# Four of the sixteen inner FFN units of a product-phase tile moved from VectorE to ScalarE, on eight cores of a Trainium2

## Chip, cores and metric

The kernel runs on all eight cores of one Trainium2 chip. Each core works alone on two sequences of the batch, with no traffic between the cores. The metric is the device time in microseconds of the slowest core; lower is better. Core 3 was the slowest of the profiled execution, and all rows below are of it.

## What is computed

The input x is 16 x 4096 x 1024. The layer is a "macaron": half an FFN, an attention with additive pooling, half an FFN.

```
x = x + 0.5 * ffn(layernorm(x))
x = x + attn(layernorm(x))
x = x + 0.5 * ffn(layernorm(x))

ffn:  s = x @ Win + bin_                        # 1024 -> 64 channels m
      h = relu(s[..., None] * W1 + b1)          # 16 inner units per channel
      g = sum over h of (h * W2) + b2           # back to 64 channels
      out = g @ Wout + bout                     # 64 -> 1024
```

Both FFNs use the same weights. attn makes q and k by 1024 x 1024 weights, pools each with a softmax over the sequence, and applies Wt and a residual. The kernel folds a whole attention of one sequence into one matrix, m_s, once the two pooled vectors are known.

## The kernel before

A core takes its two sequences (si = 0, 1) one after the other. A sequence is 4096 tokens: NT = 8 tiles of TT = 512 tokens, and a tile is four blocks b of 128 tokens. x stays in SBUF in both orders (xT_s channels by tokens, xN_s tokens by channels). Each sequence has three phases.

- Phase A: per tile, projections to the FFN channels, layernorm statistics, the first half FFN, its sum into xN_s. Its FFN goes through `ffn_in`, `inner`, `ffn_sum` and `ffn_out` as in phase C.
- Phase B: the softmax poolings and the building of m_s, small dependent steps and one block of dense matmuls.
- Phase C, the product phase: for each block, `products` multiplies xT_s by m_s (two halves of 512 columns, L580 to L587). VectorE's `x2` adds that to xN_s (L983). Beside it runs the second FFN of the tile before, and `outputs` (L596) multiplies its result go_s by Wout. VectorE's `x3` (L1037) adds that to xN_s and writes the output slot ob_s, and SyncE stores it. While the first sequence is in phase C, GpSimd's queue loads the second sequence tile by tile behind `x3`.

There is no scheduler: each engine runs its own instruction list, in the order written, with semaphore waits between the engines. In phase C, step k of TensorE's list is: products of tile k block 0; outputs of tile k-2 block 1; `ffn_in` of tile k-1; products block 1; outputs block 2; products block 2; outputs block 3; `ffn_sum` of tile k-1; products block 3; outputs of tile k-1 block 0.

The second FFN of a tile f runs so. VectorE's `moments` (L992 to L1012) makes the statistics, ScalarE's `ln_exp` (L1093, L1096) the factor r2, and VectorE's `scaled` (L1023) writes st_s. TensorE turns it (L351), and ScalarE's `ffn_in` copies it with its bias to sT_s (L1103), 128 partitions x 256. VectorE's `inner` (L733) makes the units as max(s W1, -b1), from sT_s, into 12 buffers of h_s; so unit h of a tile uses the buffer of unit h-12 (mod 12), and units 12 to 15 wait until TensorE has consumed units 0 to 3 of the same tile (semaphore p_dg). TensorE's `ffn_sum` (L359) adds the sixteen units into a PSUM bank, one 256-column matmul each, with W2 on a diagonal as the weight. Since relu(a + b) = max(a, -b) + b, the sum lacks the b W2 terms; ScalarE's `ffn_out` (L1108, L1110) adds them as the constant kap_s while it writes go_s.

VectorE's list in step k of phase C is: `moments`, x2 block 0, `scaled`, x3 block 1, x2 block 1, x3 block 2, units 0 to 7, x2 block 2, x3 block 3, units 8 to 15, x2 block 3, x3 block 0 of the next tile. ScalarE's list is: `ln_exp`, the square (L1088) of block 0, `ffn_in`, the squares of blocks 1 and 2, `ffn_out`, the square of block 3. The squares give the sum of squares for the next `moments`.

The constant kap_s is made by VectorE at the start of the program (L660 to L670). ScalarE waits for it (v_const) ahead of its first copies out of PSUM (L1116).

Of the kernel before, what the change touches and what calls it, by code (L numbers as in the profile page):

```python
# [10 lines left out]
AF = mybir.ActivationFunctionType  # L11
ALU = mybir.AluOpType
AX = mybir.AxisListType
# [6 lines left out]
FI = 16  # L20
SEQ = 4096
TT = 512
NT = SEQ // TT
# [6 lines left out]
NHS = 12  # L30
# [9 lines left out]
def build_in(nseq, stk):  # L40
# [31 lines left out]
    def sbt(name, shape, dt=F32):  # L72
        return stk.enter_context(nc.sbuf_tensor(name, list(shape), dt))
# [21 lines left out]
    colb_s = sbt("colb_s", [128, 4, NCH], BF16)  # L95
    inner_s = sbt("inner_s", [128, 3, FI])
    nb1_s = sbt("nb1_s", [128, FI])
    kt_s = sbt("kt_s", [128, FI])
    chan_s = sbt("chan_s", [128, 2])
    kap_s = sbt("kap_s", [128, 2])  # L100
# [44 lines left out]
             "v_ones", "v_const", "v_wqab", "v_wmz", "p_mean", "v_win", "s_wm", "v_wm", "v_wqc",  # L145
             "p_weff", "v_weffx", "p_wefft", "v_weff", "p_wg", "v_wg", "p_y0", "v_y0",
             "p_pj", "v_pj", "v_t0", "v_var0", "s_ln0", "s_r0", "s_sq", "v_st", "p_tr", "s_sT",
             "v_h", "p_dg", "s_g", "p_wg1", "v_xw", "p_x1", "v_x1", "v_t1", "v_var1",
             "s_ln1", "s_r1", "s_ri", "v_sc", "p_rr", "s_rr",
             "v_pm", "p_tp", "v_mx", "v_mc", "v_nb", "v_nd", "p_bc", "v_sub", "s_exp", "v_dn",  # L150
             "v_er", "p_dn", "v_rd", "p_pool", "v_px", "v_ms", "v_nm", "v_pxc", "p_pxt", "v_pxt",
# [16 lines left out]
    def fidx(si, phase, t):  # L168
        return si * 2 * NT + phase * NT + t
# [15 lines left out]
    for k in range(NT + 2):  # L185
        for b in range(4):
# [4 lines left out]
            if b == 3 and 0 <= k - 1 < NT:  # L191
                units.append(("o", k - 1, 0))
    unit_no = {u: i for i, u in enumerate(units)}


    sq_end, n_sq = {}, 0
# [99 lines left out]
    def tensor_program(e):  # L296
# [58 lines left out]
        def ffn_sum(f):  # L355
            e.wait_ge(S["s_g"], 2 * f)
            for h in range(FI):
                e.wait_ge(S["v_h"], FI * f + h + 1)
                e.matmul(pb[7][:, 0:256], w2d_s[:, h, :], h_s[:, (FI * f + h) % NHS, :],  # L359
                         start=(h == 0), stop=(h == FI - 1)).then_inc(S["p_dg"], 1)  # L360

# [267 lines left out]
    def vector_program(e):  # L629
# [27 lines left out]
        for h in range(FI):  # L657
# [10 lines left out]
        e.tensor_add(kap_s[:, 1:2], kap_s[:, 0:1], chan_s[:, 1:2]).then_inc(S["v_wmz"], 1)  # L668
        e.wait_ge(S["v_wmz"], 5)
        e.tensor_scalar(out=kap_s[:, 0:1], in0=kap_s[:, 1:2], scalar1=0.5, scalar2=None,  # L670
                        op0=ALU.mult).then_inc(S["v_const"], 1)
        e.wait_ge(S["ld_wqa"], 16)
        e.tensor_scalar(out=wqab_s[:], in0=wqab_s[:], scalar1=0.125, scalar2=None,
# [30 lines left out]

        def score_weights():
            e.wait_ge(S["p_weff"], 1)
            e.wait_ge(S["v_wmz"], 6)
            e.tensor_add(hc_s[:, 0:1], pb[5][0:H, 0:1], hb_s[:, 0:1])
            e.wait_ge(S["p_dg"], FI * (early - 1))
            for v in range(2):  # L710
                e.tensor_copy(out=pxc_s[0:H, half(v)], in_=pb[v][0:H, :]).then_inc(
                    S["v_weffx"], 1)
            e.wait_ge(S["p_wefft"], 1)
            e.tensor_copy(out=wa_s[:, :, NX:NA],
                          in_=pb[5][:, 0:NCH * H].rearrange("p (c h) -> p c h", h=H)).then_inc(
                S["v_weff"], 1)
            e.wait_ge(S["p_wg"], 1)
            e.tensor_copy(out=wx_s[0:65, D:D + NA], in_=pb[0][0:65, 0:NA]).then_inc(S["v_wg"], 1)
            e.tensor_copy(out=wx_s[96:97, D:D + NX], in_=pb[1][96:97, 0:NX]).then_inc(
                S["v_wg"], 1)  # L720
            e.wait_ge(S["p_late"], 1)
            e.tensor_copy(out=xs_s[:, 0:4 * early, 2:NS],
                          in_=pb[5][:, 0:4 * early * H].rearrange("p (b h) -> p b h", h=H)
                          ).then_inc(S["v_weff"], 1)

        def inner(f, first, end):
            if first == 0:
                e.wait_ge(S["s_sT"], f + 1)
            for h in range(first, end):
                n = FI * f + h  # L730
                if n >= NHS:
                    e.wait_ge(S["p_dg"], n - NHS + 1)
                e.tensor_scalar(out=h_s[:, n % NHS, :], in0=sT_s[:, f % 2, :],  # L733
                                scalar1=inner_s[:, 0, h:h + 1], scalar2=nb1_s[:, h:h + 1],
                                op0=ALU.mult, op1=ALU.max).then_inc(S["v_h"], 1)
# [240 lines left out]
        def phase_c(si):  # L976
# [64 lines left out]
            for k in range(NT + 2):  # L1041
                if 0 <= k - 1 < NT:
                    moments(k - 1)
                if k < NT:
                    x2(k, 0)
                if 0 <= k - 1 < NT:
                    scaled(k - 1)
                if 0 <= k - 2:
                    x3(k - 2, 1)
                if k < NT:  # L1050
                    x2(k, 1)
                if 0 <= k - 2:
                    x3(k - 2, 2)
                if 0 <= k - 1 < NT:
                    inner(fidx(si, 1, k - 1), 0, 8)
                if k < NT:
                    x2(k, 2)
                if 0 <= k - 2:
                    x3(k - 2, 3)
                if 0 <= k - 1 < NT:  # L1060
                    inner(fidx(si, 1, k - 1), 8, FI)
                if k < NT:
                    x2(k, 3)
                if 0 <= k - 1 < NT:
                    x3(k - 1, 0)
# [8 lines left out]
    def scalar_program(e):  # L1074
# [24 lines left out]
        def ffn_in(f):  # L1099
            e.wait_ge(S["p_tr"], f + 1)  # L1100
            if f >= 2:
                e.wait_ge(S["v_h"], FI * (f - 1))
            e.activation(out=sT_s[:, f % 2, :], in_=pb[6][:, 0:256], func=AF.Identity,  # L1103
                         bias=chan_s[:, 0:1], scale=1.0).then_inc(S["s_sT"], 1)

        def ffn_out(f, dst):
            e.wait_ge(S["p_dg"], FI * (f + 1))
            e.activation(out=dst[:, 0:256], in_=pb[7][0:64, 0:256], func=AF.Identity,  # L1108
                         bias=kap_s[0:64, 0:1], scale=1.0).then_inc(S["s_g"], 1)
            e.activation(out=dst[:, 256:512], in_=pb[7][64:128, 0:256], func=AF.Identity,  # L1110
                         bias=kap_s[64:128, 0:1], scale=1.0).then_inc(S["s_g"], 1)

        def turned_out(t):
            for b in (0, 2):
# [5 lines left out]
        def phase_a(si):  # L1120
            if si == 0:
                turned_out(0)
            for k in range(-1, NT + 4):
                if 0 <= k - 3 < NT:
                    t = k - 3
                    q = si * NT + t
                    ln_exp("t1", "r1", t, "v_var1", "s_ln1", "s_r1", q)
                    e.activation(out=rib_s[:, blocks(t)], in_=stats["t1"][:, blocks(t)],
                                 func=AF.Exp, bias=0.0, scale=0.5).then_inc(S["s_ri"], 1)
                if 0 <= k - 4 < NT:  # L1130
                    t = k - 4
                    e.wait_ge(S["p_rr"], si * NT + t + 1)
                    e.activation(out=gte_s[96:97, t * TT:(t + 1) * TT], in_=pb[5][96:97, :],
                                 func=AF.Copy, bias=0.0, scale=1.0).then_inc(S["s_rr"], 1)
                if 0 <= k - 1 < NT:
                    ffn_in(fidx(si, 0, k - 1))
                if si == 0 and 0 <= k and k + 1 < NT:
                    turned_out(k + 1)
                if 0 <= k < NT:
                    ln_exp("t0", "r0", k, "v_var0", "s_ln0", "s_r0", si * NT + k)  # L1140
                if k + 1 < NT:
                    e.wait_ge(S["ld_xN%d" % (k + 1)], 16 * (si + 1))
                    for b in range(4):
                        square(sq_end["a", si, k + 1] - 4 + b, 4 * (k + 1) + b, "ss0")
                if 0 <= k - 1 < NT:
                    t = k - 1
                    ffn_out(fidx(si, 0, t), gte_s[0:64, t * TT:(t + 1) * TT])
                if 0 <= k - 2 < NT:
                    t = k - 2
                    for b in range(4):  # L1150
                        e.wait_ge(S["v_x1"], 8 * (si * NT + t) + 2 * b + 2)
                        square(sq_end["b", si, t] - 4 + b, 4 * t + b, "ss1")
# [19 lines left out]
        def phase_c(si):  # L1172
            def sq(k, b):
                n = 4 * (si * NT + k) + b
                e.wait_ge(S["v_x2"], 2 * n + 2)
                square(sq_end["c", si, k] - 4 + b, 4 * k + b, "ss2")

            for k in range(NT + 1):
                if k > 0:
                    ln_exp("t2", "r2", k - 1, "v_var2", "s_ln2", "s_r2", si * NT + k - 1)  # L1180
                if k < NT:
                    sq(k, 0)
                if k > 0:
                    ffn_in(fidx(si, 1, k - 1))
                if k < NT:
                    sq(k, 1)
                    sq(k, 2)
                if k > 0:
                    if k > 1:
                        e.wait_ge(S["p_o"], 8 * (si * NT + k - 1))  # L1190
                    ffn_out(fidx(si, 1, k - 1), go_s)
                if k < NT:
                    sq(k, 3)

# [86 lines left out]
```

## Time and profile before

| | us |
|---|---|
| median of 3 runs (lowest, highest) | 997.02 (995.63, 1032.49) |
| the profiled execution, its own time | 997.43 |
| span of its slowest core (3), first to last instruction | 995.9 |
| spans of its eight cores | 987.2 to 995.9 |
| mean granted TensorE clock of the cores | 0.800 to 0.812 of full |
| busy on core 3: TensorE, VectorE, ScalarE | 736.8, 558.4, 340.2 |
| phase C of the two sequences, about | 327 to 536, 788 to 996 |

The profiled time is 1.5 us above its span and 0.4 us above the median of the runs. All times inside the trace count from the start of the span.

### The profile page before, as it was taken

Reading aid. Unit: us, or ns where it says so; the run is one execution under the profiler, and the core shown is the slowest. Engines: PE = TensorE matmul, PEld = TensorE weight load, DVE = VectorE, ACT = ScalarE, POOL = GpSimd, SP = SyncE. Lnnn points to the kernel's source line nnn. Section 1 sums busy time; section 2 is a strip of 40 time slices with the busy share of each in tenths; the row PEclk is TensorE's granted clock in tenths of the full one; section 3 lists DMA queues with packets and bytes.
Section 4 is the critical chain, followed back from the end, with each engine's and each line's share of the span. In section 5 each row is a group of like instructions: output and inputs, shape, how many; then the busy total and the mean of one; then the engine's idle time right before and its main releaser. Section 6 shows DMA issues by size and latency. Waiting matters only on the chain.

```text
span 995.9 us, 16564 instructions; the slowest of 8 cores (987.2 to 995.9 us)
## 1 busy us (share of the span) xinstructions
PE 736.8 (74%) x5262; PEld 366.8 (37%) x5262; DVE 558.4 (56%) x1532; ACT 340.2 (34%) x675; POOL 29.4 (3%) x41
## 2 busy tenths in 40 slices
PE   1367777545569999999975778745459999999995
PEld 1344354114234444444432433313324444444441
DVE  3557766642332366666665778753241256666666
ACT  1747874520001232222225888450001132222221
POOL 1100000000000000000000100000000000000000
PEclk9977777555569999999985665556559999999995
DMA  8999403806100506999989990002500002222224
GB/s 220 139 202 162 71 2 40 127 3 135 37 1 1 85 23 118 171 179 176 171 171 220 151 148 1 1 0 36 135 1 1 2 1 85 86 85 86 85 86 169
DMA packets 37448, 89.90 MB, mean 90 GB/s; under 512 B 3506, under 2 KB 11954, under 8 KB 36724
## 3 DMA queue, kind: packets, MB, share of 16 engines
q0 software_dynamic: 25632, 44.34, 32.1%
q1 hardware_dynamic: 11732, 44.50, 12.2%
q8 instruction: 46, 0.75, 0.3%
q14 instruction: 38, 0.31, 0.1%
HBM read 97.51 MB, written 35.65 MB: 134 GB/s over the span
## 4 chain that ended last, share of the span: by engine, by line
PE 63%; DVE 17%; issue 9%; ACT 6%; DMA 3%; DVEq 1%; ACTq 0%; POOL 0%; POOLq 0%; SPq 0%
PE pb L580 23%; PE pb L359 10%; PE pb L545 6%; DVE xN_s L826 6%; PE pb L596 3%; PE pb L587 3%; DVE hbuf_s L733 3%; PE pb L433 3%; DMA wxt_s<-woutT_l 2%; ACT junk_s L1088 2%; PE pb L465 2%; PE pb L583 2%; PE pb L523 1%; PE pb L490 1%; PE pb L408 1%
## 5 line engine op out<-in xcount | busy, mean ns | idle before, releaser
L1088 ACT ACTIVATE junk_s<-xN_s 128x1024 bf16<-128x1024 bf16 x192 | 202.9, 1057 | 255.3 <-DVE xN_s L983 219.1
L580 PE MATMUL pb<-m_s,xT_s 128*128 128x512 bf16 x1024 | 257.9, 380 | 1.2 <-DVE mg_s L973 1.2
L983 DVE SCALAR_TENSOR_TENSOR xN_s<-pb,stat_r,xN_s 128x512 bf16<-128x512 f32 x128 | 96.2, 751 | 135.1 <-PE pb L587 135.1
L359 PE MATMUL pb<-hbuf_s,w2d_s 128*128 128x256 bf16 x512 | 117.6, 311 | 35.3 <-DVE hbuf_s L733 35.0
L733 DVE TENSOR_SCALAR hbuf_s<-sT_s,inner_s,nb_s 128x256 bf16<-128x256 bf16 x512 | 136.7, 355 | 7.7 <-ACT sT_s L1103 7.5
L580 PEld LDWEIGHTS pb<-m_s,xT_s 128*128 128x128 bf16 x1024 | 95.9, 97 | 121.1 <-issue 13.4
L583 PE MATMUL pb<-m_s,xT_s 128*128 128x66 bf16 x512 | 99.0, 193 | 0.0
L826 DVE TENSOR_TENSOR xN_s<-pb,xN_s 128x512 bf16<-128x512 f32 x128 | 83.0, 688 | 12.6 <-PE pb L433 10.2
L359 PEld LDWEIGHTS pb<-hbuf_s,w2d_s 128*128 128x128 bf16 x512 | 50.0, 100 | 105.4 <-issue 98.2
L1037 DVE TENSOR_TENSOR r_s<-pb,xN_s 128x512 f32<-128x512 f32 x128 | 81.8, 683 | 6.5 <-PE pb L596 5.7
L433 PE MATMUL pb<-wx_s,gte_s 65*128 65x512 bf16 x128 | 63.0, 515 | 28.1 <-DVE xN_s L826 27.4
L545 PE MATMUL pb<-r_s 128*128 128x512 bf16 (+1 forms) x384 | 63.7, 329 | 14.0 <-DVE r_s L962 14.0
L583 PEld LDWEIGHTS pb<-m_s,xT_s 128*128 128x128 bf16 x512 | 49.3, 96 | 7.7
L587 PE MATMUL pb<-mg_s,gte_s 97*128 97x512 bf16 x128 | 48.4, 378 | 0.0
L1164 ACT ACTIVATE m_s<-pb 128x512 bf16<-128x512 f32 (+1 forms) x24 | 11.4, 474 | 105.7 <-PE pb L545 105.7
L545 PEld LDWEIGHTS pb<-r_s 128*128 128x128 bf16 x384 | 29.7, 99 | 48.0 <-issue 19.9
L371 PE MATMUL pb<-eyeb_s,xN_s 128*128 128x128 bf16 x256 | 24.0, 266 | 29.5 <-DVE eyeb_s L648 16.4
L596 PE MATMUL pb<-wx_s,go_s 64*128 64x512 bf16 x128 | 42.8, 424 | 3.7 <-ACT go_s L1110 2.6
L408 PE MATMUL pb<-wa_s,xT_s 128*128 128x82 bf16 (+1 forms) x512 | 36.6, 265 | 10.5 <-DVE st_s L813 4.7
L968 DVE CAST m_s<-pb 128x512 bf16<-128x512 f32 (+1 forms) x24 | 12.9, 537 | 52.2 <-PE pb L545 52.2
L433 PEld LDWEIGHTS pb<-wx_s,gte_s 65*128 65x128 bf16 x128 | 13.0, 103 | 71.3 <-issue 70.2
L408 PEld LDWEIGHTS pb<-wa_s,xT_s 128*128 128x128 bf16 x512 | 33.9, 141 | 14.3 <-issue 14.3
(182 smaller groups left out, 656.7 us busy)
## 6 DMA issues: line engine op xcount, KB each, us to landing
out<-r_s SPq DMA_DIRECT2D x64, 512.0 KB, 3.3
xN_s<-xN POOLq DMA_DIRECT2D x16, 1024.0 KB, 23.2
xT_s<-xT POOLq DMA_DIRECT2D x8, 1024.0 KB, 17.2
r_s<-wqT_l SPq DMA_DIRECT2D x1, 4096.0 KB, 19.2
r_s<-wkT_l POOLq DMA_DIRECT2D x2, 2048.0 KB, 30.2
r_s<-wq_l POOLq DMA_DIRECT2D x2, 2048.0 KB, 17.7
m_s<-wk_l POOLq DMA_DIRECT2D x2, 2048.0 KB, 18.0
r_s<-wt_l POOLq DMA_DIRECT2D x2, 2048.0 KB, 24.4
```

What stands on the lines that cost most here:

```text
L359: e.matmul(pb[7][:, 0:256], w2d_s[:, h, :], h_s[:, (FI * f + h) % NHS, :], start=(h == 0), stop=(h == FI - 1)).then_inc(S["p_dg"], 1)
L408: mm = e.matmul(pb[4][:, b * NA:b * NA + ncol], xT_s[:, k, c, blk(b)], wa_s[:, c, 0:ncol], start=(c == 0), stop=(c == NCH - 1))
L433: e.matmul(pb[u % 2][:], gte_s[0:65, blk(4 * t + u // 2)], wx_s[0:65, half(u % 2)], start=True, stop=True).then_inc(S["p_x1"], 1)
L545: mm = e.matmul(pb[u % 4][:, 0:cs.stop - cs.start], r2_s[:, j, blk(c)], r1_s[:, j, cs], start=(j == 0), stop=(j == NCH - 1))
L580: e.matmul(out[:], xT_s[:, k, c, blk(b)], m_s[:, c, half(v)], start=(c == 0), stop=False)
L583: e.matmul(ext, xT_s[:, k, c, blk(b)], m_s[:, c, D:ME], start=(c == 0), stop=False)
L587: e.matmul(out[:], gte_s[:, blk(4 * k + b)], mg_s[:, half(v)], start=False, stop=True).then_inc(S["p_mm"], 1)
L733: e.tensor_scalar(out=h_s[:, n % NHS, :], in0=sT_s[:, f % 2, :], scalar1=inner_s[:, 0, h:h + 1], scalar2=nb1_s[:, h:h + 1], op0=ALU.mult, ...
L826: e.tensor_tensor(out=xN_s[:, b, half(u % 2)], in0=pb[u % 2][:], in1=xN_s[:, b, half(u % 2)], op=ALU.add).then_inc(S["v_x1"], 1)
L983: e.scalar_tensor_tensor(out=xN_s[:, nb, half(v)], in0=pb[pair + v][:], scalar=stats["r1"][:, nb:nb + 1], in1=xN_s[:, nb, half(v)], op0=AL ...
L1037: e.tensor_tensor(out=ob_s[:, slot, half(v)], in0=pb[pair + v][:], in1=xN_s[:, nb, half(v)], op=ALU.add).then_inc(S["v_x3"], 1)
L1088: e.activation(out=junk_s[:], in_=xN_s[:, nb, :], func=AF.Square, bias=0.0, scale=1.0, accum_out=stats[key][:, nb:nb + 1]).then_inc(S["s_s ...
```

## The change

In phase C only, units 12 to 15 of a tile are made by ScalarE, as a true relu with the bias inside, by `inner_act`, which stands in ScalarE's list right behind `ffn_in` and so ahead of the squares of blocks 1 and 2. VectorE's list keeps units 0 to 11, in two groups of 8 and 4. Phase A keeps all sixteen units on VectorE.

The relu includes the bias, so the constant added in phase C covers the first twelve units alone. It is a new one, kapc_s, made by three more small VectorE instructions at the start, and v_const now comes after them. `ffn_sum` waits for units 12 to 15 on a new semaphore, s_h. The four ScalarE units keep the wait for p_dg that the buffers ask for.

```diff
+    first_act = 12
+    v_unit, s_unit = {}, {}
+    for f in range(2 * NT * nseq):
+        for h in range(FI):
+            if h >= first_act and f // NT % 2 == 1:
+                s_unit[f, h] = len(s_unit) + 1
+            else:
+                v_unit[f, h] = len(v_unit) + 1
...
         def ffn_sum(f):
             e.wait_ge(S["s_g"], 2 * f)
             for h in range(FI):
-                e.wait_ge(S["v_h"], FI * f + h + 1)
+                if (f, h) in s_unit:
+                    e.wait_ge(S["s_h"], s_unit[f, h])
+                else:
+                    e.wait_ge(S["v_h"], v_unit[f, h])
                 e.matmul(pb[7][:, 0:256], w2d_s[:, h, :], h_s[:, (FI * f + h) % NHS, :],
...
         e.tensor_scalar(out=kap_s[:, 0:1], in0=kap_s[:, 1:2], scalar1=0.5, scalar2=None,
+                        op0=ALU.mult)
+
+        e.tensor_reduce(out=kapc_s[:, 0:1], in_=kt_s[:, 0:first_act], axis=AX.X,
+                        op=ALU.add).then_inc(S["v_wmz"], 1)
+        e.wait_ge(S["v_wmz"], 6)
+        e.tensor_add(kapc_s[:, 1:2], kapc_s[:, 0:1], chan_s[:, 1:2]).then_inc(S["v_wmz"], 1)
+        e.wait_ge(S["v_wmz"], 7)
+        e.tensor_scalar(out=kapc_s[:, 0:1], in0=kapc_s[:, 1:2], scalar1=0.5, scalar2=None,
                         op0=ALU.mult).then_inc(S["v_const"], 1)
...
                 if 0 <= k - 1 < NT:
-                    inner(fidx(si, 1, k - 1), 8, FI)
+                    inner(fidx(si, 1, k - 1), 8, first_act)
...
         def ffn_in(f):
             e.wait_ge(S["p_tr"], f + 1)
             if f >= 2:
-                e.wait_ge(S["v_h"], FI * (f - 1))
+                e.wait_ge(S["v_h"], max(v_unit[g, h] for g, h in v_unit if g == f - 2))
+                e.wait_ge(S["s_h"], max([s_unit[g, h] for g, h in s_unit if g <= f - 2] + [0]))
...
+        def inner_act(f):
+            e.wait_ge(S["s_sT"], f + 1)
+            for h in range(first_act, FI):
+                n = FI * f + h
+                e.wait_ge(S["p_dg"], n - NHS + 1)
+                e.activation(out=h_s[:, n % NHS, :], in_=sT_s[:, f % 2, :], func=AF.Relu,
+                             bias=inner_s[:, 1, h:h + 1], scale=inner_s[:, 0, h:h + 1]).then_inc(
+                    S["s_h"], 1)
...
                 if k > 0:
                     ffn_in(fidx(si, 1, k - 1))
+                    inner_act(fidx(si, 1, k - 1))
                 if k < NT:
                     sq(k, 1)
                     sq(k, 2)
                 if k > 0:
                     if k > 1:
                         e.wait_ge(S["p_o"], 8 * (si * NT + k - 1))
-                    ffn_out(fidx(si, 1, k - 1), go_s)
+                    ffn_out(fidx(si, 1, k - 1), go_s, kapc_s)
```

## Rows read from the trace of the kernel before

**Rows 1.** The page's 40 slices of the span, each digit tenths: TensorE busy, and its granted clock.

```profile
PE   1367777545569999999975778745459999999995
...
PEclk9977777555569999999985665556559999999995
```

**Rows 2.** Windows of phase C, both sequences: length, busy of PE, PEld, DVE, ACT, POOL, clock, DMA share, GB/s.

```profile
327.00:536.00 209.00, 183.28 (x1072) 82.32 (x1072) 134.62 (x352) 56.73 (x112) 12.44 (x15) 0.95 0.76 144
788.00:996.00 208.00, 182.70 (x1072) 81.90 (x1072) 133.77 (x352) 52.14 (x104) 0.00 (x0) 0.95 0.21 82
```

**Rows 3.** TensorE's waits, 788 to 996: us in total, times, longest.

```profile
PE pb L351 <- DVE st_s L1023: 10.9, 8, 4.0
PE pb L359 <- DVE hbuf_s L733: 7.6, 9, 1.1
```

**Rows 4.** Timeline of TensorE, second sequence, one tile: start, us, line, what, idle before.

```profile
842.68 1.05 PE L359 MATMUL pb<-hbuf_s,w2d_s 128*128 128x256 bf16 x8
844.66 2.06 PE L359 MATMUL pb<-hbuf_s,w2d_s 128*128 128x256 bf16 x8 [0.94 <-DVE hbuf_s L733]
...
850.85 0.60 PE L596 MATMUL pb<-wx_s,go_s 64*128 64x512 bf16 x2
```

**Rows 5.** Timeline of VectorE over the same tile.

```profile
842.98 1.28 DVE L1037 TENSOR_TENSOR r_s<-pb,xN_s 128x512 f32<-128x512 f32 x2
844.18 2.13 DVE L733 TENSOR_SCALAR hbuf_s<-sT_s,inner_s,nb_s 128x256 bf16<-128x256 bf16 x8
```

**Rows 6.** Timeline of ScalarE over the same tile.

```profile
833.67 0.47 ACT L1103 ACTIVATE sT_s<-pb,chan_s 128x256 bf16<-128x256 f32 x1
...
843.22 1.06 ACT L1088 ACTIVATE junk_s<-xN_s 128x1024 bf16<-128x1024 bf16 x1 [3.67 <-DVE xN_s L983]
844.18 0.19 ACT L1088 ACTIVATION_READ_ACCUMULATOR junk_s<-xN_s 128x1 f32 x1
846.82 0.47 ACT L1108 ACTIVATE go_s<-pb,kap_s 64x256 bf16<-64x256 f32 x1 [2.46 <-PE pb L359]
847.32 0.47 ACT L1110 ACTIVATE go_s<-pb,kap_s 64x256 bf16<-64x256 f32 x1
```

**Rows 7.** Timeline of TensorE, first sequence, one `ffn_sum`.

```profile
430.80 1.05 PE L359 MATMUL pb<-hbuf_s,w2d_s 128*128 128x256 bf16 x8
...
432.78 1.04 PE L359 MATMUL pb<-hbuf_s,w2d_s 128*128 128x256 bf16 x4 [0.94 <-DVE hbuf_s L733]
...
434.10 0.86 PE L359 MATMUL pb<-hbuf_s,w2d_s 128*128 128x256 bf16 x4 [0.28 <-DVE hbuf_s L733]
```

**Rows 8.** ScalarE's groups by form, whole span: count, busy, mean ns of one, idle before.

```profile
L1088 ACT ACTIVATE junk_s<-xN_s 128x1024 bf16<-128x1024 bf16 x192 | 202.9, 1057 | 255.3 <-DVE xN_s L983 219.1 <-DVE xN_s L826 31.7
...
L1164 ACT ACTIVATE m_s<-pb 128x512 bf16<-128x512 f32 x16 | 9.6, 597 | 93.8 <-PE pb L545 93.8
...
L1080 ACT ACT_TABLE_LOAD x1 | 1.3, 1283 | 22.1 <-DMA r_s<-wqT_l 22.1
```

**Rows 9.** Timeline, second sequence: the last steps ahead of st_s.

```profile
855.15 0.20 ACT L1096 ACTIVATE stat_r<-stat_t 128x4 f32<-128x4 f32 x1
...
855.84 0.75 DVE L983 SCALAR_TENSOR_TENSOR xN_s<-pb,stat_r,xN_s 128x512 bf16<-128x512 f32 x1 [0.48 <-PE pb L587]
856.51 0.42 DVE L1023 TENSOR_TENSOR st_s<-x2w_s,stat_r 128x256 bf16<-128x256 f32 x1
```

**Rows 10.** Timeline of the program's start, around the constant kap_s.

```profile
34.25 0.16 DVE L668 TENSOR_TENSOR kap_s<-kap_s,chan_s 128x1 f32<-128x1 f32 x1
34.51 0.15 DVE L670 TENSOR_SCALAR kap_s<-kap_s 128x1 f32<-128x1 f32 x1
34.82 1.02 ACT L1116 ACTIVATE xT_s<-pb 128x1024 bf16<-128x1024 bf16 x1 [1.60 <-DVE kap_s L670]
```

**Rows 11.** VectorE at the end of the first sequence: its last `x3`.

```profile
535.04 1.29 DVE L1037 TENSOR_TENSOR r_s<-pb,xN_s 128x512 f32<-128x512 f32 x2 [0.71 <-DMA out<-r_s]
```

**Rows 12.** Window of one block of products in the first sequence, columns as in Rows 2.

```profile
508.40:514.30 5.90, 5.90 (x28) 2.40 (x27) 0.76 (x2) 0.94 (x2) 0.75 (x1) 0.73 0.93 101
```

More of the change, by code:

```diff
@@ L97, in build_in @@
     nb1_s = sbt("nb1_s", [128, FI])
+    kapc_s = sbt("kapc_s", [128, 2])
     kt_s = sbt("kt_s", [128, FI])
@@ L147, in build_in @@
              "p_pj", "v_pj", "v_t0", "v_var0", "s_ln0", "s_r0", "s_sq", "v_st", "p_tr", "s_sT",
-             "v_h", "p_dg", "s_g", "p_wg1", "v_xw", "p_x1", "v_x1", "v_t1", "v_var1",
+             "v_h", "s_h", "p_dg", "s_g", "p_wg1", "v_xw", "p_x1", "v_x1", "v_t1", "v_var1",
              "s_ln1", "s_r1", "s_ri", "v_sc", "p_rr", "s_rr",
@@ L706, in score_weights @@
             e.wait_ge(S["p_weff"], 1)
-            e.wait_ge(S["v_wmz"], 6)
+            e.wait_ge(S["v_wmz"], 8)
             e.tensor_add(hc_s[:, 0:1], pb[5][0:H, 0:1], hb_s[:, 0:1])
@@ L1101, in ffn_in, with ffn_out @@
             if f >= 2:
-                e.wait_ge(S["v_h"], FI * (f - 1))
+                e.wait_ge(S["v_h"], max(v_unit[g, h] for g, h in v_unit if g == f - 2))
+                e.wait_ge(S["s_h"], max([s_unit[g, h] for g, h in s_unit if g <= f - 2] + [0]))
             e.activation(out=sT_s[:, f % 2, :], in_=pb[6][:, 0:256], func=AF.Identity,
                          bias=chan_s[:, 0:1], scale=1.0).then_inc(S["s_sT"], 1)
-        def ffn_out(f, dst):
+        def inner_act(f):
[6 more added lines that the diff above has]
+                    S["s_h"], 1)
+        def ffn_out(f, dst, kap):
             e.wait_ge(S["p_dg"], FI * (f + 1))
             e.activation(out=dst[:, 0:256], in_=pb[7][0:64, 0:256], func=AF.Identity,
-                         bias=kap_s[0:64, 0:1], scale=1.0).then_inc(S["s_g"], 1)
+                         bias=kap[0:64, 0:1], scale=1.0).then_inc(S["s_g"], 1)
             e.activation(out=dst[:, 256:512], in_=pb[7][64:128, 0:256], func=AF.Identity,
-                         bias=kap_s[64:128, 0:1], scale=1.0).then_inc(S["s_g"], 1)
+                         bias=kap[64:128, 0:1], scale=1.0).then_inc(S["s_g"], 1)
         def turned_out(t):
@@ L1146, in phase_a @@
                     t = k - 1
-                    ffn_out(fidx(si, 0, t), gte_s[0:64, t * TT:(t + 1) * TT])
+                    ffn_out(fidx(si, 0, t), gte_s[0:64, t * TT:(t + 1) * TT], kap_s)
                 if 0 <= k - 2 < NT:
```

## The prediction, made before the changed kernel was run

> **What bounds the kernel now.** I read the slices first. TensorE is at 90% or more through both stretches of phase C and well below that elsewhere, and in phase C its clock is granted in full nearly throughout [rows 1]. The change touches phase C, two stretches of some 209 and 208 us. There TensorE is busy 183 us in each, VectorE 134, ScalarE 52 to 57 [rows 2]. So TensorE's list bounds phase C, and a microsecond counts only where TensorE waits.
>
> The waits say where. In the second sequence TensorE stands 7.6 us before `ffn_sum` (L359), for units of `inner`, and 10.9 us before L351, for st_s [rows 3]. The first of these is the one that the change can reach. But a waits view counts idle time only, so it neither bounds the gain nor says which unit is late. For that I read one tile in order of time.
>
> Units 0 to 7 are ready, and TensorE takes them in 1.05 us: a start each 0.11 us, (1.05 - 0.27)/7 with 0.27 us for one matmul. Then it waits 0.94 us for unit 8. From there its eight matmuls take 2.06 us, one each 0.256 us, (2.06 - 0.27)/7 [rows 4]. That is VectorE's pace, not TensorE's: eight units take VectorE 2.13 us, and it began unit 8 at 844.18 right behind the `x3` of block 3 that began at 842.98 [rows 5]. In all `ffn_sum` takes 4.04 us, from 842.68 to 846.72. So two things are lost: the wait for unit 8, and 0.256 - 0.11 = 0.145 us on each unit after it, which hardly shows as idle time.
>
> **The change, part by part.** All against the profiled execution's own time, 997.43 us.
>
> Units 12 to 15 leave VectorE. Unit 8 still stands behind `x3` of block 3, so TensorE still waits 0.94 us for it, and units 8 to 11 still come at VectorE's pace. If the four of ScalarE are ready by then, TensorE takes units 12 to 15 at 0.11 us each: 4 x (0.256 - 0.11) = 0.58 us less in each of the seven full-clock tiles of the second sequence, 4.1 us. In the first sequence the same wait of 0.94 us is followed by four units, a gap of 0.28 us, and four more, the last ending at 434.96 [rows 7]. Unit 11 starts there at 432.78 + 3 x 0.256 = 433.55; four more at 0.11 and the last one's 0.27 give an end at 434.26, so 0.70 us less. I take 0.7 for its seven tiles, 4.9 us. The eighth tile of either sequence runs with TensorE at half clock, where a matmul's pitch is about 0.22 us and saves 4 x 0.035, 0.1 us; the first sequence's last `x3` waits for a store anyway [rows 11], so it counts once. Sum: 9.1 us.
>
> Are ScalarE's units ready? inner_act waits for the first matmul of this same `ffn_sum` (buffers), that ends at 842.95; a waiting ScalarE follows TensorE by 0.1 us (846.72 to 846.82 [rows 4, 6]). So the relus run from 843.05. ScalarE is there in time: its copy to sT_s was at 833.67 and it stood idle before the square of block 2 for 3.67 us [rows 6]. What one relu of 256 columns with both scale and bias from SBUF costs, no row shows. From below, the two rows of 1024 and 512 columns [rows 8] give 0.90 ns a column, and so 0.37 us for 256; from above, the copies of 256 columns with a bias take 0.47 us, one each 0.50 us [rows 6], and I allow 0.1 us for the scale pointer. I take 0.50, nearest to the copies. The four end at 843.5, 844.0, 844.5 and 845.05; TensorE wants units 12 to 15 from 845.54 to 845.87 (unit 11 at 844.66 + 0.77). At 0.6 us each the last ends at 845.45, still in time. So the relus cost TensorE nothing by either end.
>
> The Trainium skill, ScalarE: Activation LUTs, "Rules for kernel authors", speaks against the move: relu belongs on VectorE, up to about 3 times faster there in bf16. The rows bear the direction out, 0.256 us against 0.50. By that page ("What ACT_TABLE_LOAD costs", bias and scale both pointers) one relu would be an estimated 0.59 us, with 0.09 of it overlapped; the sum stays as it is, since the slower engine is idle there.
>
> inner_act stands ahead of the squares of blocks 1 and 2, so those now wait for TensorE to reach `ffn_sum`. Behind them is `ffn_out`, and TensorE's outputs of block 0 wait for that. The squares run from 845.1, 1.25 us each (1.06 and 0.19 [rows 6]), to 847.6; then `ffn_out`, two copies, to 848.6. Before it was 847.8. TensorE comes to those outputs at 850.85 [rows 4], now at 850.27. So 1.7 us of the cover, the products of block 3, is left, and this costs nothing; without that cover it would be 0.8 us. The square of block 3, which `moments` needs, starts only behind VectorE's x2 of block 3, after the products that end at about 850.3, so it is not delayed either. The chain to st_s ((10.9 - 4.0)/7, about 1.0 us of wait in a full tile [rows 3]) keeps its place: r2 is out at 855.35, and `scaled` waits behind x2 until 856.5 [rows 9]. GpSimd's and SyncE's queues follow `x3`, which moves with TensorE; nothing is moved past them. The split semaphores replace one wait by one, at nothing.
>
> The start: three more VectorE instructions before v_const, two of them dependent at 0.26 us (34.25 to 34.51) and the first at about 0.1. ScalarE's first copy starts 0.31 us behind the last of them [rows 10] and TensorE, VectorE and ScalarE take turns after it. I charge all of it: +0.6 us, between 0 and 0.9.
>
> Sum: 997.43 - 9.1 + 0.6 = 988.9 us; less the 0.4 us by which the profiled execution lies above the median, 988.5 us.
>
> One item is left out of the sum. Right behind an `ffn_sum` of the first sequence the granted clock was 0.73 over a block of products that took 5.9 us [rows 12]; at full clock the same block takes 4.2 us (846.7 to 850.85 [rows 4]). A shorter pause may spare this: 0 to -1.7 us.
>
> **The rivals.** First, the first sequence is set by its transfers: DMA share 0.76 against 0.21 [rows 2], and its last `x3` waits 0.71 us for a store [rows 11]. Then its 4.9 us vanish: 993.4. Against: the full tiles of both sequences show the same wait of 0.94 us and nearly the same `ffn_sum`, with no transfer in it. 8%.
>
> Second, ScalarE's units come late. They decide from 0.70 us each (843.05 + 4p = 845.87), and at 0.85 us the gain is gone: 994 to 998. No row of this width is near it. 8%.
>
> Third, the slower one: relu is not in the function table that is loaded, so a table load of 1.28 us [rows 8] comes before the relus and again before the logarithm. The relus then end at 846.3, and TensorE's last unit starts at 846.4 instead of 846.45: the gain is gone. r2 comes at 856.63 instead of 855.35, past the 856.5 at which `scaled` starts [rows 9]: about +0.25 us in 14 tiles, and the full 1.28 us in the last tile of each sequence, where no x2 covers it. 997.0 + 3.5 + 2.6 + 0.6, less 14 times the 0.06 us left of the gain, is 1002.9. It decides from about 1.15 us of slack. Against: one load in the whole trace serves copy, identity, square, logarithm and exponential. 5%. The Trainium skill, the same page, "Table sets: the hidden batching unit", says that relu is in every set; by that rule no load is added, and the one load agrees without proving it.
>
> Fourth, the change doesn't do what it says: another wait, not VectorE's pace, ends last before units 12 to 15. Then 997 to 998. 4%.
>
> **How the numbers follow.** The forecast has 75%, and its own range is 985.5 to 991 (the relus' and start's bounds, the clock item, and runs that differ by some 1.8 us). To leave out no more than 2 in 10 I go up to the first rival and the mild part of the second: 985 to 996. A difference under 2% is about what can't be told from none here, and 2% is 20 us: faster than 977 would ask for twice the sum (1%), slower than 1017 for the table loads at five times their price (2%), so 97% lie within.
>
> **What would show it.** L359 in a full tile: units 0 to 7, the 0.94 us wait unchanged, then eight matmuls in about 1.48 us instead of 2.06, and the tile pitch 0.6 to 0.7 us shorter. L733 x448. Sixty-four relus of 0.4 to 0.6 us starting 0.1 us behind the first L359, one table load only, the squares of blocks 1 and 2 in a pair behind them. No wait of L596 for go_s in a full tile. The step I trust least is the first sequence's gap of 0.28 us. If L596 waits for go_s, or L359 for ScalarE, or L351 longer than before, the prediction is wrong there.

## The result, and the profile after

The changed kernel takes 988.9 us (median of 6 runs, 987.93 to 990.51) against 997.86 for the one before in the same comparison; ratio 0.9915, 95% interval 0.9903 to 0.9926. The forecast was 988.5, with a range of 985 to 996. Measured again later beside the experiments the ratio was 0.9899 (0.9880 to 0.9917). The comparisons leave disturbed runs out, so a median of all runs can lie further from its partner than the ratio says.

The profiled execution took 987.93 us. Its slowest core is core 0, with a span of 986.4; the eight spans run from 976.1 to 986.4, so the slowest core moved by 9.5 us (995.9 to 986.4). The rows below are of core 0 of the changed kernel, where the line numbers have moved: `ffn_sum` is L373, `inner` L755, `x2` L1005, `x3` L1059, the squares L1110, the relus of `inner_act` L1134, `ffn_out` L1140 and L1142, `outputs` L610.

TensorE's timeline over one full tile of the second sequence, answering to [rows 4]:

```profile
836.14 1.05 PE L373 MATMUL pb<-hbuf_s,w2d_s 128*128 128x256 bf16 x8
838.13 1.58 PE L373 MATMUL pb<-hbuf_s,w2d_s 128*128 128x256 bf16 x8 [0.95 <-DVE hbuf_s L755]
...
843.84 0.60 PE L610 MATMUL pb<-wx_s,go_s 64*128 64x512 bf16 x2
...
859.91 1.05 PE L373 MATMUL pb<-hbuf_s,w2d_s 128*128 128x256 bf16 x8
861.90 1.70 PE L373 MATMUL pb<-hbuf_s,w2d_s 128*128 128x256 bf16 x8 [0.94 <-DVE hbuf_s L755]
```

The first eight units and the wait of 0.95 us for unit 8 are as they were. The second eight take 1.58 us where they took 2.06: 0.48 less in this tile. In the next it is 1.70 against the 2.08 of the same tile before, 0.38 less. A tile, from one first unit to the next, is 23.77 us; before it was 24.25 (842.68 to 866.93).

VectorE and ScalarE over the same tile, answering to [rows 5] and [rows 6]:

```profile
836.45 1.28 DVE L1059 TENSOR_TENSOR r_s<-pb,xN_s 128x512 f32<-128x512 f32 x2
837.64 1.11 DVE L755 TENSOR_SCALAR hbuf_s<-sT_s,inner_s,nb_s 128x256 bf16<-128x256 bf16 x4
```

```profile
836.52 2.07 ACT L1134 ACTIVATE hbuf_s<-sT_s,inner_s 128x256 bf16<-128x256 bf16 x4 [8.91 <-PE pb L373]
838.50 1.04 ACT L1110 ACTIVATE junk_s<-xN_s 128x1024 bf16<-128x1024 bf16 x1
839.45 0.19 ACT L1110 ACTIVATION_READ_ACCUMULATOR junk_s<-xN_s 128x1 f32 x1
839.73 1.06 ACT L1110 ACTIVATE junk_s<-xN_s 128x1024 bf16<-128x1024 bf16 x1
840.69 0.19 ACT L1110 ACTIVATION_READ_ACCUMULATOR junk_s<-xN_s 128x1 f32 x1
840.78 0.45 ACT L1140 ACTIVATE go_s<-pb,kapc_s 64x256 bf16<-64x256 f32 x1
841.26 0.47 ACT L1142 ACTIVATE go_s<-pb,kapc_s 64x256 bf16<-64x256 f32 x1
```

ScalarE waits 8.91 us, starts its relus 0.38 us behind TensorE's first unit, and has all four done at 838.59, before TensorE wants the first of them. The squares follow in a pair, go_s is complete at 841.73, and TensorE asks for it at 843.84: 2.1 us to spare.

The group of the relus by form, and TensorE's waits from 782 to 987, answering to [rows 3]:

```profile
L1134 ACT ACTIVATE hbuf_s<-sT_s,inner_s 128x256 bf16<-128x256 bf16 x64 | 33.2, 589 | 126.5 <-PE pb L373 126.5
```

```profile
PE pb L362 <- DVE st_s L1045: 10.9, 8, 4.0
PE pb L373 <- DVE hbuf_s L755: 7.6, 9, 1.1
```

A relu is 589 ns long, but four take 2.07 us, so one starts each 0.49 us. The waits view is the same as before to the tenth of a microsecond, although TensorE's list got 3.4 us shorter there. A matmul's 0.27 us covers a pitch of 0.256 us, so the pace of VectorE never counted as idle time in this sequence, and its removal can't be seen there either.

How the gain divides, by the first product (L594, before L580) and the last output (L610, before L596) of each phase C on each core, mean of the eight cores:

| | before | after | difference |
|---|---|---|---|
| start to first phase C | 325.3 | 323.4 | -1.9 |
| first phase C | 206.2 | 200.0 | -6.2 |
| between | 254.2 | 253.6 | -0.6 |
| second phase C | 202.2 | 198.7 | -3.5 |

The second phase C is within 0.3 us on all cores of a kernel. The first and third rows differ between cores of one kernel by about 5 us, so their differences say nothing. The slowest core alone gained less than the cores on average because core 0 was slow in just these two parts (325.0 and 256.9).

Both phases C taken apart, on the same eight cores, up to the end of the last output (us, before and after):

| | first phase C | second phase C |
|---|---|---|
| the first seven `ffn_sum` together | 29.45, 24.53: -4.9 | 27.80, 24.55: -3.25 |
| the eighth | 5.62, 5.24: -0.4 | 5.41, 5.24: -0.2 |
| what lies between the eight | 135.1, 133.5: -1.6 | 133.4, 133.4: 0 |
| behind the eighth | 5.7, 6.4: +0.7 | 5.2, 5.2: 0 |

The first phase C gained more than the second. One cause is the clock, the -1.6 between the sums. Windows of the first phase C's second half, for cores 0 and 3 before and then cores 0 and 3 after (columns as in [rows 2]); they end before the last tile:

```profile
450.00:512.00 62.00, 54.85 (x318) 24.47 (x317) 40.69 (x104) 16.15 (x32) 4.95 (x6) 0.97 0.81 161
...
450.00:512.00 62.00, 56.18 (x325) 25.25 (x324) 42.21 (x111) 16.27 (x32) 4.92 (x6) 0.97 0.87 176
```

```profile
450.00:504.00 54.00, 49.34 (x299) 22.91 (x299) 34.50 (x89) 21.83 (x44) 4.17 (x5) 1.00 0.87 174
...
450.00:504.00 54.00, 49.77 (x304) 23.11 (x305) 33.19 (x87) 20.75 (x43) 4.93 (x6) 1.00 0.89 172
```

Before, every one of the eight cores shows 0.97 there, a short stretch at the lower level of 1.2 GHz; after, every one shows 1.00. That stretch is 3.4 us long on each core, and the tile that holds it is 1.7 us longer than its neighbours (26.2 against 24.5 us on core 6). The block of products that took 5.9 us [rows 12] has this answer:

```profile
501.70:506.00 4.30, 4.30 (x29) 2.02 (x28) 0.75 (x1) 1.98 (x4) 0.75 (x1) 1.00 0.91 129
```

The other cause is VectorE's second pause in the first sequence [rows 7], gone with units 12 to 15. TensorE in one `ffn_sum` there:

```profile
474.42 1.05 PE L373 MATMUL pb<-hbuf_s,w2d_s 128*128 128x256 bf16 x8
476.41 1.58 PE L373 MATMUL pb<-hbuf_s,w2d_s 128*128 128x256 bf16 x8 [0.94 <-DVE hbuf_s L755]
```

It ends 3.57 us after its begin, where the one in [rows 7] took 4.16. That one was among the shorter: before, the full tiles of the first sequence took 4.14 to 4.38 us on the eight cores, and the seventh up to 4.69, against 4.05 in the second. At the end of the first sequence core 0 gave something back. VectorE's last `x3` wait three times for stores, where [rows 11] had one wait of 0.71 us:

```profile
523.63 1.29 DVE L1059 TENSOR_TENSOR r_s<-pb,xN_s 128x512 f32<-128x512 f32 x2 [1.06 <-DMA out<-r_s]
525.85 1.29 DVE L1059 TENSOR_TENSOR r_s<-pb,xN_s 128x512 f32<-128x512 f32 x2 [0.93 <-DMA out<-r_s]
528.09 1.29 DVE L1059 TENSOR_TENSOR r_s<-pb,xN_s 128x512 f32<-128x512 f32 x2 [0.95 <-DMA out<-r_s]
```

That is the +0.7 us of the table. It varies between executions: when the changed kernel was profiled again, the stretch behind the eighth sum was 5.65 us in the mean, as before the change, so a cost of the change is not shown there.

### The profile page after: what moved, and what is told of

It is laid out like the page before. It is cut to its first block, busy times and chain, and to the rows that moved or that the text cites. A ratio compares the mean times of both kernels' runs of the same rounds, so it can differ in the third digit from the quotient of the medians.

```text
span 986.4 us, 16616 instructions; the slowest of 8 cores (976.1 to 986.4 us)
## 1 busy us (share of the span) xinstructions
PE 728.0 (74%) x5262; PEld 364.4 (37%) x5262; DVE 541.6 (55%) x1471; ACT 370.3 (38%) x739; POOL 29.9 (3%) x41
## 4 chain that ended last, share of the span: by engine, by line
PE 61%; DVE 18%; issue 9%; ACT 7%; DMA 4%; DVEq 1%; ACTq 0%; POOL 0%; POOLq 0%; SPq 0%
PE pb L594 23%; PE pb L373 8%; PE pb L559 6%; DVE xN_s L848 6%; ACT junk_s L1110 3%; PE pb L610 3%; PE pb L601 3%; PE pb L447 3%; DMA wxt_s<-woutT_l 3%; PE pb L479 2%; DVE hbuf_s L755 2%; DVE r_s L1059 2%; PE pb L597 2%; PE pb L537 1%; PE pb L504 1%
## 5 line engine op out<-in xcount | busy, mean ns | idle before, releaser
L594 PE MATMUL pb<-m_s,xT_s 128*128 128x512 bf16 x1024 | 256.2, 378 | 1.2 <-DVE mg_s L995 1.2
L1110 ACT ACTIVATE junk_s<-xN_s 128x1024 bf16<-128x1024 bf16 x192 | 202.7, 1055 | 130.7 <-DVE xN_s L1005 93.3
L1005 DVE SCALAR_TENSOR_TENSOR xN_s<-pb,stat_r,xN_s 128x512 bf16<-128x512 f32 x128 | 96.0, 750 | 140.9 <-PE pb L601 140.9
L594 PEld LDWEIGHTS pb<-m_s,xT_s 128*128 128x128 bf16 x1024 | 95.5, 97 | 120.1 <-issue 11.5
L373 PE MATMUL pb<-hbuf_s,w2d_s 128*128 128x256 bf16 x512 | 111.9, 308 | 33.1 <-DVE hbuf_s L755 33.0
L755 DVE TENSOR_SCALAR hbuf_s<-sT_s,inner_s,nb_s 128x256 bf16<-128x256 bf16 x448 | 119.1, 343 | 7.7 <-ACT sT_s L1126 7.7
L1059 DVE TENSOR_TENSOR r_s<-pb,xN_s 128x512 f32<-128x512 f32 x128 | 81.6, 682 | 9.9 <-PE pb L610 6.8
L373 PEld LDWEIGHTS pb<-hbuf_s,w2d_s 128*128 128x128 bf16 x512 | 49.9, 99 | 97.1 <-issue 90.9
L1134 ACT ACTIVATE hbuf_s<-sT_s,inner_s 128x256 bf16<-128x256 bf16 x64 | 33.2, 589 | 126.5 <-PE pb L373 126.5
L610 PE MATMUL pb<-wx_s,go_s 64*128 64x512 bf16 x128 | 42.8, 424 | 4.3 <-ACT go_s L1142 2.6
L1190 ACT ACTIVATE xs_s<-xs_s 128x512 f32<-128x512 f32 x4 | 2.5, 635 | 99.2 <-DVE xs_s L891 99.2
```

Source lines behind the costliest of these rows:

```text
L594: e.matmul(out[:], xT_s[:, k, c, blk(b)], m_s[:, c, half(v)], start=(c == 0), stop=False)
L610: e.matmul(pb[2 * (i % 2) + v][:], go_s[:, blk(b)], wx_s[0:64, half(v)], start=True, stop=True).then_inc(S["p_o"], 1)
L1005: e.scalar_tensor_tensor(out=xN_s[:, nb, half(v)], in0=pb[pair + v][:], scalar=stats["r1"][:, nb:nb + 1], in1=xN_s[:, nb, half(v)], op0=AL ...
L1059: e.tensor_tensor(out=ob_s[:, slot, half(v)], in0=pb[pair + v][:], in1=xN_s[:, nb, half(v)], op=ALU.add).then_inc(S["v_x3"], 1)
L1110: e.activation(out=junk_s[:], in_=xN_s[:, nb, :], func=AF.Square, bias=0.0, scale=1.0, accum_out=stats[key][:, nb:nb + 1]).then_inc(S["s_s ...
```

## The experiments

The theory: the time lies in how early each unit is ready when TensorE comes to it, and in nothing else of the change. The rivals: a shorter VectorE list pays wherever the units go; the gain is the clock's; and, for the larger moves, ScalarE's slower units become the bound. Each kernel ran beside the kernel before on the same chip, in five rounds.

**The constant alone.** The kernel before, with `kapc_s` made and read by nobody.

```diff
         e.tensor_scalar(out=kap_s[:, 0:1], in0=kap_s[:, 1:2], scalar1=0.5, scalar2=None,
+                        op0=ALU.mult)
+        e.tensor_reduce(out=kapc_s[:, 0:1], in_=kt_s[:, 0:12], axis=AX.X,
+                        op=ALU.add).then_inc(S["v_wmz"], 1)
...
+        e.tensor_scalar(out=kapc_s[:, 0:1], in0=kapc_s[:, 1:2], scalar1=0.5, scalar2=None,
                         op0=ALU.mult).then_inc(S["v_const"], 1)
```

> The kernel before, with only the start of the change: the second constant (three more VectorE instructions ahead of v_const), which nothing reads; all sixteen units stay on VectorE. Theory (VectorE's pace on the last four units is what the change removes; the constant is a charge): ScalarE's first copy out of PSUM starts 0.8 us later as in the changed kernel, phase C stays as before (24.3 us a tile, ffn_sum 4.0 us), so 0.5 to 1 us slower, ratio 1.0005 to 1.001. Rival (the clock of phase C is luck of timing, and a shift of the start alone spares the stretch at half clock in the first sequence): about 1 to 1.5 us faster, no half-clock stretch in phase C.

Ratio 0.9995 (0.9980 to 1.0010): no difference of the times that can be told, so the charge of the start is neither shown nor excluded in them. On the eight cores both phases C were as before (206.0 and 202.2 us), and the granted clock was 0.97 in the first one on each of them. So a shifted start does not spare the stretch at 1.2 GHz, and the rival falls.

**The constant made later.** The changed kernel, with the three instructions in phase A's third step.

```diff
+                if si == 0 and k == 2:
+                    phase_c_constant()
...
         def phase_c(si):
+            e.wait_ge(S["v_kapc"], 3)
             for k in range(NT + 1):
```

> The changed kernel with its second constant made in phase A's third step, off the path, and waited for by ScalarE at the start of phase C. Theory: gets back the 0.8 us of the start, 988.1 where the changed kernel has 988.9; phase C as in the changed kernel. Rival (the start's shift is absorbed by later waits in phase A): no difference.

Ratio 0.9914 (0.9884 to 0.9944). The interval holds the theory's 988.1 and the rival's 988.9 alike, so the times decide nothing. The traces show how much of the charge reaches TensorE. VectorE and ScalarE around the constant in the changed kernel, answering to [rows 10], then TensorE's first projections before and in the changed kernel:

```profile
34.38 0.15 DVE L684 TENSOR_SCALAR kap_s<-kap_s 128x1 f32<-128x1 f32 x1
34.82 0.17 DVE L687 TENSOR_REDUCE kapc_s<-kt_s 128x1 f32<-128x12 f32 x1 [0.29 <-issue]
...
35.36 0.15 DVE L692 TENSOR_SCALAR kapc_s<-kapc_s 128x1 f32<-128x1 f32 x1
...
35.66 1.02 ACT L1148 ACTIVATE xT_s<-pb 128x1024 bf16<-128x1024 bf16 x1 [3.18 <-DVE kapc_s L692]
```

```profile
41.17 1.92 PE L408 MATMUL pb<-wa_s,xT_s 128*128 128x66 bf16 x32 [1.16 <-DVE xT_s L749]
...
41.62 1.92 PE L422 MATMUL pb<-wa_s,xT_s 128*128 128x66 bf16 x32 [1.16 <-DVE xT_s L771]
```

The two kernels must be counted from a common event, the last instruction of kap_s (34.51 before, 34.38 in the changed kernel). ScalarE's copy starts 0.31 us behind it before and 1.28 us in the changed kernel, so 0.97 us later. The first projections start 6.66 us behind it before, and 7.24 in the changed kernel. The kernel with the constant made later shows 6.66 again and the one with the constant alone 7.24, on each of the eight cores. So the charge is 0.58 us at the projections, and 0.39 of the copy's delay was absorbed on the way: the rival is right for that part. Whether the 0.58 us reaches the end of the kernel is not shown, because the first phase C starts anywhere from 287 to 294 us behind kap_s in all four kernels.

**The relus behind the squares.** The same four units on ScalarE, in another place of its list.

```diff
                     ffn_in(fidx(si, 1, k - 1))
-                    inner_act(fidx(si, 1, k - 1))
                 if k < NT:
                     sq(k, 1)
                     sq(k, 2)
                 if k > 0:
+                    inner_act(fidx(si, 1, k - 1))
```

> The changed kernel with inner_act behind the squares of blocks 1 and 2 instead of ahead of them. Theory (the gain is that units 12 to 15 are ready when TensorE wants them): the square of block 2 ends about 1.7 us after ffn_sum begins, the relus come one each 0.5 us behind it, the last one ends about 3.8 us after the begin, so ffn_sum takes about 4.2 us, as before or a little more: 996 to 999, the gain is gone, and TensorE waits for ScalarE at L373. Rival (a shorter list of VectorE is what pays, wherever ScalarE does the units): stays near 989.

1002.17 us, ratio 1.0033 (1.0020 to 1.0047): the gain is gone and a loss stands in its place, so the rival of the shorter VectorE list falls. TensorE in a full tile and in the first tile of the second sequence (core 1):

```profile
870.96 1.05 PE L373 MATMUL pb<-hbuf_s,w2d_s 128*128 128x256 bf16 x8
872.95 1.59 PE L373 MATMUL pb<-hbuf_s,w2d_s 128*128 128x256 bf16 x7 [0.94 <-DVE hbuf_s L755]
874.75 0.27 PE L373 MATMUL pb<-hbuf_s,w2d_s 128*128 128x256 bf16 x1 [0.22 <-ACT hbuf_s L1134]
```

```profile
823.23 1.04 PE L373 MATMUL pb<-hbuf_s,w2d_s 128*128 128x256 bf16 x4 [0.39 <-DVE hbuf_s L755]
824.76 0.27 PE L373 MATMUL pb<-hbuf_s,w2d_s 128*128 128x256 bf16 x1 [0.50 <-ACT hbuf_s L1134]
...
826.23 0.27 PE L373 MATMUL pb<-hbuf_s,w2d_s 128*128 128x256 bf16 x1 [0.22 <-ACT hbuf_s L1134]
```

The full tile's sum takes 4.06 us, as before. The first tile's goes at ScalarE's 0.49 us from unit 12 on and ends 4.7 us after its begin at 821.80, where the kernel before took 3.5. And the granted clock was 0.98 from 880 to 960 us on all eight cores, where the kernel before shows 1.00; TensorE just behind one `ffn_sum`:

```profile
948.00:951.50 3.50, 3.50 (x11) 1.21 (x9) 0.14 (x1) 0.85 (x2) 0.00 (x0) 0.52 0.00 0
```

That is the second phase C's 205.0 us against 202.2: 1.2 us in the first tile and about 1.6 us by the clock. The expectation of 996 to 999 left out both.

**Two units instead of four.** `first_act = 14`.

> The changed kernel with two units (14, 15) on ScalarE instead of four. Theory: half of the pace gain, ffn_sum about 3.8 us instead of 3.6, some 0.25 us less than before in each of 14 full tiles, so 3.5 us, plus the 1.5 us if the half-clock stretch of the first sequence is spared, less 0.8 us at the start: 992.5 to 995. Rival (any easing suffices, the gain is one of clock or of a single late unit): 989 as with four.

994.33 us, ratio 0.9955 (0.9940 to 0.9971), and the second phase C at 200.7 us lies between 202.2 and 198.7. The granted clock was 1.00 on every core from 450 to 504 us. So the pace gain goes with the number of units, while the clock's part comes with the first two.

**The changed kernel once more**, as a mark on the chip of the three below.

> The changed kernel once more, beside the runs of the kernel before on this chip and as the mark for the kernels below. Both theories: ratio 0.990 to 0.993.

989.49 us, ratio 0.9899 (0.9880 to 0.9917).

**Units 8 to 11 on ScalarE**, 12 to 15 on VectorE (the constant made later in this and the next two).

```diff
-                    inner(fidx(si, 1, k - 1), 8, first_act)
+                    inner(fidx(si, 1, k - 1), 12, FI)
...
-                    inner_act(fidx(si, 1, k - 1))
+                    inner_act(fidx(si, 1, k - 1), range(8, 12))
```

> The changed kernel with ScalarE making units 8 to 11 and VectorE 12 to 15, and the constant made later. Units 8 to 11 use buffers that are free early, so ScalarE makes them right behind its copy of the FFN input, long before ffn_sum, and its squares are not held. Theory (only unit readiness at TensorE counts): TensorE takes units 0 to 11 without a stop in about 1.5 us, waits some 0.5 us for unit 12, then takes four at VectorE's 0.256 us; ffn_sum about 3.05 us instead of 3.6, 0.5 us less in 14 tiles: ratio to before 0.983 to 0.986. Rival (which units move is of no matter, four fewer on VectorE is what pays): same as the changed kernel, 0.991.

981.5 us, ratio 0.9824 (0.9808 to 0.9840), just under the theory's 0.983 to 0.986 and far from the rival's 0.991:

```profile
857.92 1.48 PE L373 MATMUL pb<-hbuf_s,w2d_s 128*128 128x256 bf16 x12
859.91 1.06 PE L373 MATMUL pb<-hbuf_s,w2d_s 128*128 128x256 bf16 x4 [0.51 <-DVE hbuf_s L757]
```

VectorE has four fewer units here too, but these four were the ones for which TensorE stood idle; the sum takes 3.05 us.

**Units 8 to 15 on ScalarE.**

```diff
+                    inner_act(fidx(si, 1, k - 1), range(8, 12))
                 if k < NT:
                     sq(k, 1)
+                if k > 0:
+                    inner_act(fidx(si, 1, k - 1), range(12, FI))
+                if k < NT:
                     sq(k, 2)
```

> ScalarE makes units 8 to 15: 8 to 11 behind its copy, 12 to 15 between the squares of blocks 1 and 2; VectorE keeps 0 to 7. Theory: the twelve early units go at 0.11 to 0.13 us each, the last four at ScalarE's 0.5 us each from 0.4 us behind the begin of ffn_sum, so it takes about 2.8 us: 0.2 us less a tile than with 8 to 11 alone, ratio 0.979 to 0.984. Rival (ScalarE as slower engine becomes the bound): ratio above 0.991.

978.2 us, ratio 0.9786 (0.9768 to 0.9804), at the lower edge of the expected range. VectorE's second group of units is gone from its list. Now ScalarE ends last, but for two units and not for four, and the sum takes 2.88 us:

```profile
853.58 1.89 PE L373 MATMUL pb<-hbuf_s,w2d_s 128*128 128x256 bf16 x14
855.70 0.27 PE L373 MATMUL pb<-hbuf_s,w2d_s 128*128 128x256 bf16 x1 [0.22 <-ACT hbuf_s L1136]
856.19 0.27 PE L373 MATMUL pb<-hbuf_s,w2d_s 128*128 128x256 bf16 x1 [0.22 <-ACT hbuf_s L1136]
```

**The sum in two parts.** ScalarE makes 0 to 3 and 12 to 15, VectorE 4 to 11, and TensorE adds units 0 to 3 ahead of the products of block 2, which frees the buffers of 12 to 15 a block earlier. ScalarE makes 0 to 3 behind `ffn_in` and 12 to 15 behind the square of block 1.

```diff
                     outputs(si, k - 2, 2)
+                if 0 <= k - 1 < NT:
+                    ffn_sum(fidx(si, 1, k - 1), 0, 4)
                 if k < NT:
                     products(si, k, 2)
...
-                    ffn_sum(fidx(si, 1, k - 1))
+                    ffn_sum(fidx(si, 1, k - 1), 4)
```

> ScalarE makes units 0 to 3 and 12 to 15, VectorE 4 to 11, and TensorE adds units 0 to 3 one block of products earlier, so that the buffers of units 12 to 15 come free before ffn_sum proper. Theory: all units are ready when TensorE comes to them; both parts of the sum take about 2.2 us together instead of 3.6 in the changed kernel and 4.0 in the one before, 1.8 us less a tile than before in 14 tiles, about 1.5 us less in each last tile: ratio 0.965 to 0.972. Rival (something else then ends last in ffn_sum, such as the x3 of block 3 or bank reuse in the products behind it): 0.98 or more.

969.98 us, ratio 0.9696 (0.9673 to 0.9718): the best kernel of the study, some 2% below the changed one. TensorE (core 2) no longer waits in either part:

```profile
868.25 0.61 PE L373 MATMUL pb<-hbuf_s,w2d_s 128*128 128x256 bf16 x4
873.50 1.49 PE L373 MATMUL pb<-hbuf_s,w2d_s 128*128 128x256 bf16 x12
```

The two take 2.1 us, where the kernel before took 4.0, and the second phase C is 187.0 us. ScalarE works beside it:

```profile
864.68 2.07 ACT L1138 ACTIVATE hbuf_s<-sT_s,inner_s 128x256 bf16<-128x256 bf16 x4
868.79 1.06 ACT L1114 ACTIVATE junk_s<-xN_s 128x1024 bf16<-128x1024 bf16 x1 [2.03 <-DVE xN_s L1011]
...
869.84 2.06 ACT L1138 ACTIVATE hbuf_s<-sT_s,inner_s 128x256 bf16<-128x256 bf16 x4
```

## Why the prediction held, and where its terms were off

- What bounds phase C: TensorE's list, with the units' readiness inside `ffn_sum`. Shown by the row of experiments: a full tile's sum in the second sequence takes 4.05, 3.8, 3.6, 3.05, 2.9 and 2.1 us with ratios of 1, 0.996, 0.990, 0.982, 0.979 and 0.970, whichever engine makes the units. The kernel with the relus behind the squares has a full tile's sum of 4.06 us too, and its 1.0033 comes from its first tile and the clock.
- The wait for unit 8 stays: measured 0.95 us and 0.94 us.
- The second sequence's term was mis-sized. It was 0.58 us a full tile, 4.1 us, and measured 0.39 to 0.49, 3.25 us, for units 12 to 14 went at some 0.13 us each and not at 0.11, and the last one came 0.17 to 0.28 us behind the one before it. So two of the signs that the prediction named, eight matmuls in 1.48 us and a tile pitch 0.6 to 0.7 us shorter, did not come in the second sequence: 1.58 us at best, and 0.39 to 0.5 us. In the first sequence the pitch was 0.5 to 0.8 us shorter.
- The first sequence's term, 4.9 us, measured 4.9. That owes something to luck. It stood on one tile, and the full tiles of that sequence differed by some half a microsecond before; the slower pace after the change and the longer sums before it happened to balance.
- The eighth tiles: 0.1 us was taken, and counted once; they gave 0.4 and 0.2 us.
- The clock item was left out of the sum, as 0 to 1.7 us. It came nearly in full on all eight cores, 1.6 us, and that made up for the missing pace of the second sequence. So the close agreement of 988.5 and 988.9 is in part errors that cancel.
- ScalarE's relus: 0.49 us apart, as taken (0.50). A single one is 589 ns, so the Trainium skill's price, from ScalarE: Activation LUTs, "What ACT_TABLE_LOAD costs" (the estimate was 0.59 us, with 0.09 of overlap), agrees with the trace to the hundredth. The Trainium skill, ScalarE: Activation LUTs, "Rules for kernel authors", puts relu on VectorE because that is faster per element. Per unit the trace agrees (0.26 against 0.49 us), but as a choice for this kernel the measurement decides otherwise: 64 units on ScalarE gained 0.8%, and 128 with the sum in two parts 3.0%.
- Squares and go_s: 2.1 us of cover left, forecast 1.7. TensorE's wait for go_s is the one of the last tile, as before.
- The start: forecast 0.6 us, measured 0.58 at TensorE's first projections. No effect on the time of the kernel is shown.
- The rivals. Transfers do not set the first sequence, which gained more than the second; what lies behind the eighth sum of that sequence ran from 5.2 us to 8.4 on the eight cores. ScalarE was not late in the changed kernel; placed behind the squares it was, and that is how the second rival looks. No table load was added: the whole trace of the changed kernel has one, as before. And no other wait ended last before units 12 to 15, the fourth rival.

Open: why a short stretch at 1.2 GHz appears where it does; why TensorE takes the last units at 0.13 us and the very last later still (the new semaphore is hardly the reason: unit 13 came 0.13 us behind unit 12 in the tile of [rows 7] too, where there is none, and with units 8 to 11 on ScalarE twelve in a row went at 0.11); and why VectorE's unit 12 took 0.64 us instead of 0.34 in that tile of the first sequence, which is the gap in [rows 7]. What the store waits of the last blocks cost was not tried by itself.

## What to carry to other kernels

A consumer that is fed at a pace just under its own instruction length shows no idle time. Compare the pitch of its instructions with the pitch when their inputs are ready, not the waits. Then ask of each operand when it can be made at the earliest. A slower engine with nothing to do can make it at no cost if its buffer is free, as ScalarE did here, and if what holds the buffer is the same loop, move the consumer's first steps forward. A new instruction's place in its engine's list can be worth more than the whole move: the same four relus gave 0.8% in one place and took 0.3% in another.

## What the hardware showed unexpectedly

The granted clock of TensorE in a phase that it fills is not steady. Before, the first phase C held a stretch of 3.4 us at 1.2 GHz on each of the eight cores, ahead of its last tile, and it cost 1.7 us; the second phase C held none. In the changed kernel, and with two units on ScalarE, neither phase held one ahead of its last tile. With the relus behind the squares both phases held one on each core (0.98 over 80 us in the second).

The length of a full tile's `ffn_sum` alone does not sort these cases. Sums of 4.05 us went without such a stretch in the second phase C before, and so did 3.97 to 4.11 us in the first phase C with two units on ScalarE, while 4.07 us with the relus behind the squares went with one. What brings such a stretch about, these runs don't show.
